# Reordering Sync's issues in a graph network's plain passes, and moving two subtractions of a bf16 split to POOL

## The edit

In the plain passes Sync's calls come in another order: the loads of features go three turns ahead and stand before the stores, the one-hot blocks are loaded after the stores, and a wait for the first feature subtraction (`f_s1`) guards the buffer. ScalarE copies the first feature part after its one-hots instead of before. In the relational pass POOL does the two subtractions of the split, one after its third gather and one after its sixth, for the turn three before; ScalarE's copies of the second and third part move within its turn; and VectorE's first reduction into `vals` waits for POOL's first subtraction.

```diff
--- before.py
+++ after.py
@@ -459,6 +459,8 @@
                 sp.wait_ge(ev("parts_ready"), {"l0a": 1, "l0b": 2, "l2": 4}[p])
                 def features_in(i, par):
                     if p == "l0b":
+                        if not (isinstance(i, int) and i < 2):
+                            sp.wait_ge(f_s1, i - 1)
                         settle(sp)
                         sp.dma_start(f_x[par], ef_flat[:, ds(i * PIECE, PIECE)]).then_inc(f_in[par], 16)
 
@@ -470,23 +472,27 @@
                             sp.dma_start(ef_parts_flat(j)[:, ds(i * PIECE, PIECE)], f_parts[par][q]).then_inc(f_out[par], 16)
 
                 dst_onehots(0, 0)
-                dst_onehots(1, 1)
                 features_in(0, 0)
                 features_in(1, 1)
                 for it in range(5):
                     key(it)
+                features_in(2, 0)
+                features_out(0, 0)
                 with sp.Fori(0, (TURNS - 5) // 2) as it:
                     for j in range(2):
-                        features_out(it * 2 + j, j)
-                        features_in(it * 2 + (j + 2), j)
-                        key(it * 2 + (j + 5))
-                        dst_onehots(it * 2 + (j + 2), j)
-                for b in range(TURNS - 3, BLOCKS):
-                    if b < TURNS + 2:
-                        features_out(b - 2, b % 2)
-                    if b < TURNS:
-                        features_in(b, b % 2)
-                    dst_onehots(b, b % 2)
+                        if p == "l0b":
+                            features_in(it * 2 + (j + 3), 1 - j)
+                            key(it * 2 + (j + 5))
+                            features_out(it * 2 + (j + 1), 1 - j)
+                        else:
+                            key(it * 2 + (j + 5))
+                        dst_onehots(it * 2 + (j + 1), 1 - j)
+                for b in range(TURNS - 3, BLOCKS + 1):
+                    if b + 1 < TURNS:
+                        features_in(b + 1, (b + 1) % 2)
+                    if b <= TURNS:
+                        features_out(b - 1, (b - 1) % 2)
+                    dst_onehots(b - 1, (b - 1) % 2)
 
             def l1_rows():
 
@@ -634,20 +640,45 @@
 
                 pool.wait_ge(ev("wrote"), 48)
 
-                def turn(it, par):
+                def part_of(at, q):
+                    return V1[:, ds(at, SLOTS), q:q + 1, :].rearrange("p c q f -> p (c q) f")
+
+                def rest1(it, par, at):
+                    pool.wait_ge(u_hi, it + 1)
+                    pool.wait_ge(u_lo, it + 1)
+                    nc.gpsimd.tensor_tensor(rest1v, vals[par], part_of(at, 0), ALU.subtract).then_inc(u_r1, 1)
+
+                def rest2(it, at):
+                    pool.wait_ge(u_mid, it + 1)
+                    nc.gpsimd.tensor_tensor(rest1v, rest1v, part_of(at, 1), ALU.subtract).then_inc(u_r2, 1)
+
+                def turn(it, par, rests=True):
+                    if rests:
+                        at = turn_at(mybir.EngineType.Pool, it - 3)
                     pool.wait_ge(u_stage, it + 1)
                     pool.wait_ge(u_x, it + 1)
                     settle(pool)
                     for k in range(ND1):
+                        if k == 3 and rests:
+                            rest1(it - 3, 1 - par, at)
+                        if k == 6 and rests:
+                            rest2(it - 3, at)
                         pool.indirect_dma_start(
                             out=tring1[par][:, NT1 + k, :], out_offset=None, in_=x_table,
                             in_offset=bass.IndirectOffsetOnAxis(ap=tstage1[par][:, k:k + 1].bitcast(U32), axis=0),
                         ).then_inc(u_dma[par], 16)
 
-                turn(0, 0)
-                with pool.Fori(0, TURNS // 2) as it:
+                pool.wait_ge(ev("sched1"), 16)
+                turn(0, 0, rests=False)
+                turn(1, 1, rests=False)
+                turn(2, 0, rests=False)
+                with pool.Fori(0, (TURNS - 3) // 2) as it:
                     for j in range(2):
-                        turn(it * 2 + (j + 1), 1 - j)
+                        turn(it * 2 + (j + 3), 1 - j)
+                for w in range(TURNS - 3, TURNS):
+                    at = turn_at(mybir.EngineType.Pool, w)
+                    rest1(w, w % 2, at)
+                    rest2(w, at)
 
             l1_gather()
             te_gather("l2", table[2], ev("wrote"), 64)
@@ -712,11 +743,11 @@
                         copy(f_parts[par][q], source[par]).then_inc(done, 1)
 
                 def turn(it, par, half, stage=True):
-                    feature_part(it, par, 0, f_in[par], half * 16 + 16, f_x, f_c0, half)
                     if stage:
                         source_onehots(it + 2, par)
                     if not (isinstance(it, int) and it == 0):
                         feature_part(it - 1, 1 - par, 2, f_s2, it, f_rest, f_c2)
+                    feature_part(it, par, 0, f_in[par], half * 16 + 16, f_x, f_c0, half)
                     act.wait_ge(t_dma[par], half * (16 * ND) + landed(n, par, 0))
                     if p == "l2":
                         act.wait_ge(t_weigh, it + 1)
@@ -765,15 +796,12 @@
                     return V1[:, ds(at, SLOTS), q:q + 1, :].rearrange("p c q f -> p (c q) f")
 
                 def turn(it, par, half, first=False, second=False, rows=True, ahead=True, values=True):
-                    if not (first or second):
-                        at = turn_at(ACTE, it - 2)
-                        act.wait_ge(u_r1, it - 1)
-                        copy(value_part(at, 1), rest1v).then_inc(u_mid, 1)
                     if ahead:
                         source_onehots(it + 2, par)
                     if not (first or second):
-                        act.wait_ge(u_r2, it - 1)
-                        copy(value_part(at, 2), rest1v).then_inc(u_lo, 1)
+                        at = turn_at(ACTE, it - 2)
+                        act.wait_ge(u_r1, it + 1)
+                        copy(value_part(at, 1), rest1v).then_inc(u_mid, 1)
                     if rows:
                         act.wait_ge(u_dma[par], half * (16 * ND1) + 16 * ND1)
                         act.wait_ge(u_red, it * SETS1 + 2 * SETS1)
@@ -781,6 +809,9 @@
                         copy(xcur[par], tring1[par]).then_inc(u_x, 1)
                         if ahead:
                             stage_turn(it + 2, par)
+                    if not (first or second):
+                        act.wait_ge(u_r2, it - 1)
+                        copy(value_part(at, 2), rest1v).then_inc(u_lo, 1)
                     if values and not first:
                         at = turn_at(ACTE, it - 1)
                         act.wait_ge(u_val, it + 2)
@@ -1097,6 +1128,8 @@
                 def w_reduce(it, par, j):
                     n = chunks(j)
                     dve.wait_ge(u_prod, it * WSETS + (j + 3))
+                    if j == 0:
+                        dve.wait_ge(u_r1, it + 1)
                     v.tensor_reduce(vals[par][:, 2 * j:2 * j + n, 0:F], prods[j][:, 0:n], X, ALU.add).then_inc(u_msum, 1)
 
                 def scalars(it, par):
@@ -1108,22 +1141,7 @@
                     dve.wait_ge(u_msum, it * WSETS + 2 * WSETS)
                     v.tensor_tensor(vals[par][:, :, F:VW1], vals[par][:, :, 0:F], scal[par].unsqueeze(2).to_broadcast([P, SLOTS, F]), ALU.mult).then_inc(u_val, 1)
 
-                def part_of(at, q):
-                    return V1[:, ds(at, SLOTS), q:q + 1, :].rearrange("p c q f -> p (c q) f")
-
-                def rest1(it, par, at):
-                    dve.wait_ge(u_hi, it + 1)
-                    dve.wait_ge(u_lo, it + 1)
-                    v.tensor_tensor(rest1v, vals[par], part_of(at, 0), ALU.subtract).then_inc(u_r1, 1)
-
-                def rest2(it, at):
-                    dve.wait_ge(u_mid, it + 1)
-                    v.tensor_tensor(rest1v, rest1v, part_of(at, 1), ALU.subtract).then_inc(u_r2, 1)
-
                 def turn(it, par, look=True, weigh=True, split=True, ahead=True, first=False):
-                    if split:
-                        at = turn_at(DVE, it - 2)
-                        rest1(it - 2, par, at)
                     if weigh:
                         scalars(it - 1, 1 - par)
                     order = []
@@ -1139,14 +1157,10 @@
                         if behind is not None:
                             (reduce if behind[0] == "look" else w_reduce)(*((it, par) if behind[0] == "look" else (it - 1, 1 - par)), behind[1])
                         behind = one
-                        if n == 3 and split:
-                            rest2(it - 2, at)
                         if n == 2 and look:
                             relations(it, par, not first)
                         if n == 6 and ahead:
                             find(it + 1, 1 - par)
-                    if len(order) < 4 and split:
-                        rest2(it - 2, at)
                     if len(order) < 7 and ahead:
```

(1 more changed line is left out.)

## The program it belongs to

```python
h = relu(gcn_conv(x, row, col, W1, b1)); out = gcn_conv(h, row, col, W2, b2)   # layer 0
...
h_src = h[src]                                                # layer 1, relational
e = concatenate([h_src @ Ws.T, he @ Ws.T, h[dst] @ Ws.T]) @ Wa.T
msg = einsum('ei,eio->eo', h_src, W_rel[rel_type]) * e
h_out = segment_sum(msg, dst)
...
messages = x[src] * edge_probs[:, None] * weight              # layer 2
out = segment_sum(messages, dst)
...
w_m = efeat @ W_msg + b_msg; w_a = efeat @ W_attn + b_attn    # layer 3, softmax by destination
```

## Baseline

| what | value |
|---|---|
| time, median of 3 runs | 6095.37 us (6093.9 to 6096.09) |
| the profiled execution's own time | 6081.09 us |
| its span | 6079.3 us |
| TensorE matmul busy | 4402.2 us (72%) |
| VectorE busy | 4283.1 us (70%) |
| ScalarE busy | 2931.0 us (48%) |
| POOL busy | 3405.8 us (56%) |
| mean granted TensorE clock, of full speed | 0.89 |

### One profiled run, no edit

How to read it: one execution, slowest core, us unless ns; L and a number is a source line. 1 busy time by engine, 2 the same in 40 slices (tenths; PEclk the granted TensorE clock), 3 DMA queues, 4 the chain that set the end, 5 groups by cost and what they waited for, 6 DMA issues and landing times. The chain is left out here.

```text
span 6079.3 us, 123535 instructions
## 1 busy us (share of the span) xinstructions
PE 4402.2 (72%) x28821; PEld 3170.3 (52%) x28822; DVE 4283.1 (70%) x7439; ACT 2931.0 (48%) x6167; POOL 3405.8 (56%) x2627
## 2 busy tenths in 40 slices
PE   0258865555555888885888477777777799999994
PEld 0246654444443666653666365666666555555552
DVE  5756644333335999994666477777777899999998
ACT  2446634444432333332665255555556455555552
POOL 2058854444434777762887477777775144444442
PEclk9999976777766898896999699999999899999997
DMA  2433432333332333332433233333333222222221
GB/s 91 169 72 92 92 76 65 80 85 79 86 84 62 82 78 78 82 80 53 93 90 87 53 64 64 65 65 65 64 66 65 58 66 66 66 66 65 65 65 27
DMA packets 384233, 451.95 MB, mean 74 GB/s; under 512 B 154895, under 2 KB 316378, under 8 KB 384065
## 3 DMA queue, kind: packets, MB, share of 16 engines
q1 hardware_dynamic: 308710, 429.80, 25.4%
q0 software_dynamic: 73920, 21.42, 5.4%
q10 hardware_dynamic: 1560, 0.18, 0.0%
HBM read 396.47 MB, written 52.05 MB: 74 GB/s over the span
## 5 line engine op out<-in xcount | busy, mean ns | idle before, releaser
L620 POOL DMA_INDIRECT work<-table,work x990 | 1214.6, 1227 | 1067.3 <-issue 504.1
L1599 PE MATMUL bank<-msplit,work 125*128 125x208 bf16 x8910 | 1092.7, 281 | 437.6 <-DVE wide L988 400.8
L605 POOL DMA_INDIRECT ring<-table,stage x825 | 997.3, 1209 | 320.5 <-issue 318.3
L1599 PEld LDWEIGHTS bank<-msplit,work 125*128 125x128 bf16 x8910 | 861.0, 109 | 507.9 <-DVE wide L988 400.3
L666 ACT ACTIVATE wide<-wide 125x240 f32 (+2 forms) x715 | 318.0, 447 | 1080.5 <-DMA wide<-in_efT 351.9
L642 POOL DMA_INDIRECT wide<-x_table,wide x495 | 610.5, 1233 | 321.3 <-issue 136.6
L1370 DVE TENSOR_TENSOR_SCAN work<-work,carry,bank 128x375 f32<-128x375 f32 x600 | 563.6, 981 | 249.2 <-issue 236.3
L662 POOL TENSOR_TENSOR work<-work 125x768 f32<-125x768 f32 x200 | 364.5, 1822 | 579.5 <-ACT work L874 579.5
L988 DVE TENSOR_TENSOR wide<-bank,work 125x416 f32<-125x416 f32 (+1 forms) x825 | 438.0, 541 | 179.4 <-PE bank L1599 177.6
L1748 PE MATMUL bank<-work 125*125 125x512 f32 x1200 | 549.6, 594 | 0.0
L1609 PE MATMUL bank<-wide 125*128 x2700 | 388.7, 200 | 213.4 <-issue 193.5
(11 more groups left out here) (251 smaller groups left out, 8217.0 us busy)
## 6 DMA issues: line engine op xcount, KB each, us to landing
wide<-S_dram SPq DMA_DIRECT2D x240, 480.0 KB, 3.4
work<-pen_dram SPq DMA_DIRECT2D x300, 187.5 KB
work<-key_dram SPq DMA_DIRECT2D x165, 281.2 KB
work<-in_dst_flat SPq DMA_DIRECT2D x200, 183.1 KB
work<-ef_parts SPq DMA_DIRECT2D x500, 72.5 KB
S_dram<-work SPq DMA_DIRECT2D x60, 480.0 KB, 2.5
wide<-rel_dram SPq DMA_DIRECT2D x55, 468.8 KB
ef_parts<-wide SPq DMA_DIRECT2D x330, 58.6 KB
```

Source lines behind the costliest of these rows:

```text
L605: pool.indirect_dma_start(out=ring[:, k, 0:width], out_offset=None, in_=source, in_offset=bass.IndirectOffsetOnAxis(ap=stage[:, k:k + 1].b ...
L620: pool.indirect_dma_start(out=tring[par][:, NT + k, :], out_offset=None, in_=source, in_offset=bass.IndirectOffsetOnAxis(ap=tstage[par][:, ...
L1599: ins = mm(bank[:, j % 4, c * 256:c * 256 + UW], oh[par][:, m, (2 * j + c) * P:(2 * j + c) * P + 128], parts[:, q, m, :, :].rearrange("p f ...
```

## Forecast, written ahead of the run

It took a chain through Sync's feature load to bound the second plain pass, and POOL to become the relational layer's limit. Sum: 6095 - 232 + 40 = 5903 us, range 5830 to 5980.

## Timing with the edit

New time over old: 0.9638, so faster.

The changed kernel took 5874.23 us (median of 4 runs, 5869.02 to 5878.59) beside 6094.64 us of the kernel before on the same chip: a ratio of 0.9638, 95% interval 0.9621 to 0.9655, or 220 us less. The forecast was 5903 us, 5830 to 5980.

A forecast was written before the change was run, and what follows sets the result against it.

The forecast's parts named there:

- The wait ends: Second plain pass: the 6.6 us wait per turn for the feature load goes; turn 15.7 to 11.4 us, saving 232 us.
- Who ends it: Second plain pass: issuing the load earlier leaves 9.1 us; ScalarE's later copy adds VectorE's products and reduction, making 10.6 us.
- The 0.8 us allowed for the one-hot blocks: Second plain pass: one-hot blocks now come from behind the stores; 0.8 us a turn allowed, 10.6 to 11.4 us.
- Ahead of and behind the passes: First and third plain passes: they only get a later block load, priced at zero.
- POOL becomes the limit: Relational layer: nine gathers plus two subtractions make 16.25 to 16.4 us; turn grows some 0.75 us, 40 us over 53 turns.
- The late last part: Relational layer: the last bf16 part comes a turn later for TensorE's sums; slack was seen, no cost added.
- the case that was priced at 2.5 us a turn: Relational layer: late parts stall TensorE, 133 us; with only 54 us gained in plain passes, 6174 us; slower given 0.04.

## Afterwards

### Why the prediction was right in its sum, and where its steps were off

**Main cause: shown.** The gain of 220 us (ratio 0.9638) comes from the second plain pass, where ScalarE and with it VectorE waited some 6.6 us a turn for a feature load that Sync issued behind six stores. Its turn fell from 15.70 to 11.17 us, 245 us over 54 turns. With the plain passes' change alone the kernel took 5851.5 us, and with the relational part alone 6106.5 us, beside 6092 us of before.

**The wait ends: right.** The prediction had the load's wait go and a turn of 11.4 us; measured 11.17, and no wait for the load is left. The term was -232 us and came out at -245 us. That it came so near is in part luck, by the next step.

**Who ends it: off.** The prediction gave the whole credit to Sync's new order and took ScalarE's later copy as a pure cost of 1.5 us a turn. By its sum, Sync's order with the copy at its old place would make 9.9 us a turn (9.1 + 0.8). Neither half does it all alone: with only Sync's order the turn was 12.70 us (kernel 5946.9 us), with only ScalarE's 13.00 us (kernel 5970.0 us), with both 11.17. With Sync's order alone the load arrives in time, but the copy stands early in ScalarE's turn and then waits 3.1 us for the stores of two turns ago to free its buffer, while TensorE waits 3.1 us for a one-hot block behind the next stores. Putting the copy behind 4.7 us of one-hot work hides the stores' landing: what was priced at 1.5 us more took 1.5 us off (12.70 to 11.17). The cost does exist inside that: the two products and the reduction now stand in the chain, and ScalarE waits 1.7 us a turn for the subtraction behind them, 0.3 us before. The 0.8 us allowed for the one-hot blocks were 1.1 us in half of the turns.

**Ahead of and behind the passes: put at zero.** The prediction gave a later block load no cost. The first turn of the second pass comes 15 us later (99.7 to 115.0 us after the pass before), and 8.5 us of that arise ahead of the pass. There VectorE waits 51.7 us for TensorE's last sums instead of 46.5, with the new order of Sync (51.7 us too with the plain passes' change alone, 46.3 us with the relational part alone). The other 3 us come one step later and go with the relational part: a wait of 17.7 us instead of 14.7 (17.1 us with that part alone, 14.7 us with the plain passes' alone); why stays open. The same shows behind the second pass: the stretch to the relational layer took 96.3 to 97.4 us in the three kernels with Sync's old order and 102.1 to 103.9 us in the five with the new one. So the new order costs some 5 us behind each of these two passes; that it is the later block loads that do it is likely and not shown. The other 6.8 us of the 15 are the first copy's new place behind the third set of one-hots; the first subtraction of values, counted from the same row, comes only 0.6 us later, so they are hardly time lost.

**POOL becomes the limit: right, but mis-sized.** The prediction had nine gathers in 13.55 us and two subtractions at 1.35 us each, a turn of 16.25 to 16.4 us and +40 us; beside the 15.70 us of the turn it read, its own sum gives 0.55 to 0.7 us a turn, 30 to 37 us. One subtraction of 480 columns took 1.05 us, not 1.2, and it runs in part inside the pause of 0.30 us that follows each gather anyway, so it adds 0.94 us. 13.55 + 1.88 makes 15.4 us; measured 15.81 beside 15.65 of before, +9 us. Four other kernels with this layer had 15.64 to 15.73, so the 9 us are at the upper end of a spread from nothing to 9. The 0.2 to 0.4 us above 15.4 are in part stretched gathers (mean 1.248 beside 1.233 us); the rest isn't settled. That POOL is the limit is shown by a dose: with one subtraction more the turn grew by 1.29 us and the kernel by 70 us. And POOL's waits for ScalarE in this layer went from 100.2 to 27.2 us.

**The late last part: slack that was not there.** The prediction saw room for the last bf16 part, which comes a turn later. TensorE, which had no such wait before, waits 108.0 us in 47 turns for ScalarE's copy of it, 2.3 us each, and that copy waits for POOL's second subtraction. As POOL sets the turn, how much of the 9 us this costs is not shown; the case that was priced at 2.5 us a turn did not come.

**Why VectorE's relief brought nothing.** It gave up two instructions of 0.66 and 0.64 us and a wait of about 0.95 us, and was still busy 782.76 of 860 us of this layer (786.77 of 840 before). It waits 56 us for TensorE there instead of 51 us for ScalarE, and some of its own instructions got longer while POOL subtracts. The product of attention and values, before and after:

```profile
L1109 DVE TENSOR_TENSOR wide<-wide x55: 409/410/411, 1921.2 to 2764.2; 125x240 f32<-125x240 f32 x55
```

```profile
L1142 DVE TENSOR_TENSOR wide<-wide x55: 409/882/1891, 1695.8 to 2547.5; 125x240 f32<-125x240 f32 x55
```

Its median went from 410 to 882 ns, while the products that read one operand from PSUM kept their 676 ns. One instruction in two turns shows when: the first ends just behind POOL's subtraction (2006.64 to 2007.69 us), the second meets none.

```profile
2006.03 1.77 DVE L1096 TENSOR_TENSOR wide<-iota,per_edge 125x78 f32<-125x78 f32 x1
...
2021.51 0.23 DVE L1096 TENSOR_TENSOR wide<-iota,per_edge 125x78 f32<-125x78 f32 x1
```

By the Trainium skill, "GPSIMD Engine Reference", section "Key points", POOL shares its SBUF interfaces with VectorE and contends with VectorE instructions that have two SBUF inputs; the trace agrees, in which operations were stretched and which weren't.

**A cost far away: not foreseen.** The relational part alone made the kernel 13 us slower, though its 54 turns together grew by only 3 us: the last loop of layer 3, whose code is the same, took 1202.1 us instead of 1192.6 (1201.4 us in the changed kernel). With 28 tiny fills on VectorE behind the relational layer of the changed kernel, which move the later code back by as many instructions, the loop took 1190.4 us and the kernel 5859.5 us. So the place of the code sets it, shown by that run; what in the place does it stays open.

**The sum: near by errors that cancel.** The result lies 29 us under the forecast of 5903 us. 18 us of that are the gap between the medians (220 us) and the two profiled executions (202.5 us). In the traces the sum missed by 10 us: l0b gave 13 us more than forecast and the relational turns cost 31 us less, while the start of l0b took 15 us back, the stretch behind it 6 and the last layer 13. That terms put at nothing and a term too large offset each other is luck.

### What to carry to other kernels

Where one queue issues loads and stores, ask of each wait what stands ahead of the transfer in the queue, and after moving the load ask what the stores hold up next: here it was the buffers that they read and the blocks queued behind them. Moving the load or its consumer alone took 3.0 or 2.7 us off the turn, both 4.5. Work moved from a busy engine to one with gaps must leave it room: POOL had 2.1 us of waiting in a turn and got 1.9 us of work, and that made it the limit while the engine that was relieved gained nothing. And where a stage that nobody touched changes its time, look at the waits that nothing releases, and try the same code at its old place before giving the time to anything else.

### What the runs showed of the hardware that was not expected

- A VectorE loop's pause at its turnaround depends on where its code lies: 51.5 us in 97 waits before, 63.0 us in 98 with less code ahead of it, 51.8 us in 97 with 28 fills added, for 9 to 11 us over 100 iterations.
- A POOL subtraction between two gathers costs less than its own length: 0.94 us for one of 1.05 us, as it uses part of the 0.30 us pause after a gather.
- While POOL subtracts, VectorE's instructions with both operands in SBUF stretch: the median of a 125x240 product from 410 to 882 ns, one of 125x78 from 222 to 757 ns, while products with one operand in PSUM kept 676 ns.
